# Edge weights in edge order beside the neighbour sum, and messages over pairs under plain and scaled masks

### What does this kernel compute?

```python
# layer 0: neighbour sum
neigh = jax.ops.segment_sum(node_feats[src], dst, num_segments=n)
# layer 1: weights of each edge, messages, and their sum
h = jax.nn.silu(edge_scalars @ fc_w1 * (1.0 / math.sqrt(NES))) * SILU_NORM      # 8 -> 64
w = h @ fc_w2 * (1.0 / math.sqrt(FCN))                                          # 64 -> 256
w_a, w_b, w_c, w_d = (w[:, :MUL], w[:, MUL:2 * MUL], w[:, 2 * MUL:3 * MUL], w[:, 3 * MUL:])
mid0 = w_a * xg0 * ea0
mid1 = w_b * jnp.einsum('euc,ec->eu', xg1, ea1) * INV_SQRT3
mid2 = (w_c * xg0)[:, :, None] * ea1[:, None, :]
mid3 = (w_d * ea0)[:, :, None] * xg1
agg = jax.ops.segment_sum(mids, edge_dst, num_segments=n)
```

### What does the change do?

The two layers that make an edge's weights move from the message stage into the neighbour sum. There they go through the edges in their order, in 52 groups of four blocks of 256: one transpose and four first-layer products a group, and one second-layer product of 512 columns a block, with a block-diagonal weight matrix. ScalarE scales two of the four weights by ea0 and stores 260 words an edge (weights and attributes) to DRAM through two buffers.

The message stage goes over the 232 pairs of the neighbour sum, two in a step, unrolled. It loads each pair's weights from DRAM and gathers by the indices kept from the pairing. VectorE makes only plain products. ScalarE makes three more masks per chunk of 128 edges, scaled by the three components of ea1. TensorE sums under four masks into one bank a pair: per chunk one product of 256 columns under the plain mask and three under the scaled ones, of 128 columns each, the first of the first chunk of 256. The tables of the former blocks, made by chained VectorE operations in the setup, go away. The constant ramp shrinks from 3,125 to 256 columns, and the normalised rows get their memory for each layer apart. Cut to its core:

```diff
-EB = 256
-NEB = (E + T * (EB - 1)) // EB
-SLOTS = 8
-NEB = -(-NEB // SLOTS) * SLOTS
+TAIL = 256
+LANES = 256
+WREC = D + 4
...
-            chain(dve.tensor_tensor(count_b[:, :], e.start[:, 1:T + 1], e.start[:, 0:T], ALU.subtract))
-            chain(dve.tensor_scalar(blk_y[:, :], count_b[:, :], 1.0 / EB, (EB - 1) / EB - 0.5 + 0.5 / EB, ALU.mult, ALU.add))
...
-            dve.tensor_copy(k.block_start[0:1, :], ps_table[:, 0, 0:NEB])
-            dve.tensor_copy(k.block_tile[0:1, :], ps_table[:, 1, 0:NEB])
+            chain(dve.tensor_copy(k.lane[:, :], ps_number[:, :]))
...
+            chain(dve.tensor_scalar(k.pair_start[0:1, :], block_row[0:1, 0:NPAIR], float(SB), None, ALU.mult))
...
-    RING, OB, ZB = 12, 4, 4
+    RING, OB, ZB, WB = 12, 4, 4, 2
+    QB = 4
+    NW = NB // QB
+    assert NW * QB == NB and NPAIR >= NB
...
+        rec = [ph.sb(f"rec{b}", [128, QB, KC, REC]) for b in range(3)]
+        attr_t = [ph.sb(f"attr_t{b}", [128, 128]) for b in range(2)]
+        hid = [ph.sb(f"hid{b}", [128, QB, 128]) for b in range(2)]
+        wide = [ph.sb(f"wide{b}", [128, QB, KC, WREC]) for b in range(2)]
...
+        ps_w = [ph.ps(f"w{b}", [128, KC, D]) for b in range(WB)]
...
+            for g in range(NW):
+                sp.wait_ge(w_kept, QB * (g + 1))
+                sp.dma_start(k.edge_w[g * QB * SB:(g + 1) * QB * SB, :].rearrange("(b p u) w -> p b (u w)", b=QB, u=KC),
+                             wide[g % 2][:, :, :, :].rearrange("p b u w -> p b (u w)")).then_inc(stored[g % 2], 16)
+                if g + 3 < NW:
+                    load(g + 3)
...
+            def turn(g):
+                pe.wait_ge(rec_in[g % 3], 16 * (g // 3 + 1))
+                if g >= 1:
+                    pe.wait_ge(kept, g)
+                pe.transpose(ps_t[:, :], rec[g % 3][:, :, :, :].rearrange("p b u w -> p (b u w)"), k.ident[:, :])\
+                  .then_inc(turned, 1)
+
+            def first_layer(g):
+                pe.wait_ge(kept, g + 1)
+                if g >= 1:
+                    pe.wait_ge(hid_made, g)
+                for b in range(QB):
+                    last = pe.matmul(ps_e[:, b, :], fc1[:, b, :], attr_t[g % 2][:, :],
+                                     start=True, stop=True)
+                last.then_inc(hid_sum, 1)
+
+            def second_layer(g, b):
+                q = g * QB + b
+                pe.wait_ge(hid_made, g + 1)
+                if q >= WB:
+                    pe.wait_ge(w_kept, q - WB + 1)
+                pe.matmul(ps_w[q % WB][:, :, :].rearrange("p u d -> p (u d)"), hid[g % 2][:, b, :],
+                          fc2[:, :, :, :].rearrange("p u k v -> p (u k v)"), start=True, stop=True).then_inc(w_sum, 1)
+
+            pe.wait_ge(fc_in, 16 * 10)
+            pe.wait_ge(fc2_made, 8)
+            turn(0)
+            turn(1)
+            first_layer(0)
...
+                g, b = n // QB, n % QB
+                if g < NW:
+                    if b == 0 and g + 2 < NW:
+                        turn(g + 2)
+                    if b == 2 and g + 1 < NW:
+                        first_layer(g + 1)
+                    second_layer(g, b)
...
+            def keep(g):
+                act.wait_ge(turned, g + 1)
+                act.activation(attr_t[g % 2][:, :], ps_t[:, :], ACT.Copy).then_inc(kept, 1)
+
+            def silu(g):
+                act.wait_ge(hid_sum, g + 1)
+                act.activation(hid[g % 2][:, :, :], ps_e[:, :, :], ACT.Silu, scale=1.0 / math.sqrt(8)).then_inc(hid_made, 1)
+
+            def keep_weights(g, b):
+                q = g * QB + b
+                to, r = wide[g % 2], rec[g % 3]
+                if b == 0:
+                    if g >= 2:
+                        act.wait_ge(stored[g % 2], 16 * (g // 2))
+                    act.activation(to[:, :, :, D:WREC], r[:, :, :, 9:13], ACT.Copy)
+                act.wait_ge(w_sum, q + 1)
+                for u in range(KC):
+                    act.activation(to[:, b, u, 0:128], ps_w[q % WB][:, u, 0:128], ACT.Copy, scale=r[:, b, u, 8:9])
+                act.activation(to[:, b, :, 128:D], ps_w[q % WB][:, :, 128:D], ACT.Copy).then_inc(w_kept, 1)
...
+            for g in range(NW):
+                for b in range(QB):
+                    keep_weights(g, b)
+                    if b == 0 and g + 2 < NW:
+                        keep(g + 2)
+                    if b == 2 and g + 1 < NW:
+                        silu(g + 1)
...
+    RS, MB, ZB = 4, 3, 8
+    CH = 2 * KC
+    NST = NPAIR // 2
     with Phase(nc, "msg") as ph:
+        w = ph.sb("w", [128, RS, CH, WREC])
+        got = ph.sb("got", [128, RS, CH, 4, MUL])
+        plain = [ph.sb(f"plain{b}", [128, CH, P]) for b in range(MB)]
+        scaled = [ph.sb(f"scaled{b}", [128, 3, CH, P]) for b in range(MB)]
+        prod = [ph.sb(f"prod{b}", [128, CH, 12, MUL]) for b in range(2)]
+        ps_z = [ph.ps(f"z{b}", [128, 8, MUL]) for b in range(ZB)]
+        w_in, got_in = ph.sems("w_in", RS), ph.sems("got_in", RS)
+        masked, scaled_made, made, summed, added, zeroed = (
+            ph.sem(x) for x in ("masked", "scaled_made", "made", "summed", "added", "zeroed"))
         block = ph.ctx.enter_context(nc.Block())
         @block.sync
         def _(sp):
+            for s in range(NST):
+                if s >= RS:
+                    sp.wait_ge(made, s - RS + 1)
+                    sp.wait_ge(scaled_made, s - RS + 1)
+                for h in range(2):
+                    n = 2 * s + h
+                    start = sp.value_load(k.pair_start[0:1, n:n + 1], min_val=0, max_val=(NB - 1) * SB)
+                    sp.dma_start(w[:, s % RS, KC * h:KC * h + KC, :].rearrange("p u w -> p (u w)"),
+                                 k.edge_w[ds(start, SB), :].rearrange("(p u) w -> p (u w)", u=KC)).then_inc(w_in[s % RS], 16)
         @block.gpsimd
         def _(pool):
+            for s in range(NST):
+                if s >= RS:
+                    pool.wait_ge(made, s - RS + 1)
+                for c in range(CH):
+                    n, u = 2 * s + c // KC, c % KC
+                    pool.indirect_dma_start(
+                        got[:, s % RS, c, :, :].rearrange("p k v -> p (k v)"), None, k.y_dram,
+                        bass.IndirectOffsetOnAxis(ap=k.pair_src[:, n, u:u + 1].bitcast(U32), axis=0)).then_inc(got_in[s % RS], 16)
+        @block.scalar
+        def _(act):
+            for s in range(NST):
+                act.wait_ge(masked, s + 1)
+                act.wait_ge(w_in[s % RS], 32 * (s // RS + 1))
+                if s >= MB:
+                    act.wait_ge(summed, s - MB + 1)
+                for c in range(CH):
+                    for x in range(3):
+                        last = act.activation(scaled[s % MB][:, x, c, :], plain[s % MB][:, c, :], ACT.Copy,
+                                              scale=w[:, s % RS, c, D + x:D + x + 1])
+                last.then_inc(scaled_made, 1)
         @block.tensor
         def _(pe):
+            pe.wait_ge(zeroed, 2)
+            for s in range(NST):
+                pe.wait_ge(scaled_made, s + 1)
+                pe.wait_ge(made, s + 1)
+                if s >= ZB // 2:
+                    pe.wait_ge(added, 1 + 2 * (s - ZB // 2 + 1))
+                mask, by, p = plain[s % MB], scaled[s % MB], prod[s % 2]
+                for h in range(2):
+                    z = ps_z[(2 * s + h) % ZB]
+                    for u in range(KC):
+                        c = KC * h + u
+                        pe.matmul(z[0:P, 0:4, :], mask[:, c, :], p[:, c, 0:4, :], start=(u == 0), stop=False)
+                    for x in range(3):
+                        for u in range(KC):
+                            c = KC * h + u
+                            if x == 0 and u == 0:
+                                last = pe.matmul(z[0:P, 4:8, :].rearrange("p (o k) v -> p o k v", o=2), by[:, x, c, :],
+                                                 p[:, c, 4:12, :].rearrange("p (o k) v -> p o k v", o=2)[:, :, 0:4:3, :],
+                                                 start=False, stop=False)
+                            else:
+                                last = pe.matmul(z[0:P, 4:6 + x:1 + x, :], by[:, x, c, :], p[:, c, 4 + x:8:3 - x, :],
+                                                 start=False, stop=(x == 2 and u == KC - 1))
                 last.then_inc(summed, 1)
         @block.vector
         def _(dve):
+            def mask(s):
+                if s >= MB:
+                    dve.wait_ge(summed, s - MB + 1)
+                dve.tensor_tensor(plain[s % MB][:, :, :], k.iota[:, 0:P].unsqueeze(1).to_broadcast([128, CH, P]),
+                                  k.pair_dst[:, 2 * s:2 * s + 2, :].rearrange("p n u -> p (n u)").unsqueeze(2)
+                                  .to_broadcast([128, CH, P]), ALU.is_equal).then_inc(masked, 1)
+            def products(s):
+                p = prod[s % 2]
+                y, v = got[:, s % RS, :, :, :], w[:, s % RS, :, 0:D].rearrange("p c (k v) -> p c k v", v=MUL)
```

(183 more changed lines are left out.)

108 lines of the change are left out of this document (10 added, 98 removed).

### What did one profiled run look like?

How to read it: one execution, slowest core, us unless ns; L and a number is a source line. 1 busy time by engine, 2 the same in 40 slices (tenths; PEclk the granted TensorE clock), 3 DMA queues, 4 the chain that set the end, 5 groups by cost and what they waited for, 6 DMA issues and landing times. The chain is left out here.

```text
span 2745.4 us, 41012 instructions
## 1 busy us (share of the span) xinstructions
PE 2051.8 (75%) x9596; PEld 1505.3 (55%) x9596; DVE 1332.3 (49%) x3326; ACT 943.7 (34%) x3343; POOL 1098.6 (40%) x1138
## 2 busy tenths in 40 slices
PE   0027777777779659994147999999999979969990
PEld 0014444444446649994145666666666665559990
DVE  3623333333322662222737999999999951031111
ACT  0000000000024403231335777777777744413330
POOL 0027777777710014552005666666666400012220
PEclk9956665666679559997578999999999989979995
DMA  2233333333310129995113333333333400035542
GB/s 76 77 115 105 105 105 105 105 105 106 105 41 0 55 94 313 353 350 185 48 47 86 88 89 89 87 90 89 88 89 87 63 28 19 19 127 185 176 151 97
DMA packets 212758, 298.00 MB, mean 109 GB/s; under 512 B 61031, under 2 KB 159117, under 8 KB 212234
## 3 DMA queue, kind: packets, MB, share of 16 engines
q0 software_dynamic: 53760, 146.87, 18.5%
q1 hardware_dynamic: 155392, 144.41, 16.5%
q10 hardware_dynamic: 3540, 5.96, 0.6%
HBM read 265.14 MB, written 32.00 MB: 108 GB/s over the span
## 5 line engine op out<-in xcount | busy, mean ns | idle before, releaser
L1764 POOL DMA_INDIRECT msg_got<-y_dram,msg_rec x464 | 450.2, 970 | 379.5 <-DMA msg_rec<-recs 254.4
L712 PE MATMUL sum_ps_sum<-sum_got,sum_onehot 128*125 128x256 f32 x928 | 420.0, 602 | 173.0 <-DMA sum_got<-xn_dram,pair_src 170.2
L701 POOL DMA_INDIRECT sum_got<-xn_dram,pair_src x464 | 445.9, 961 | 192.3 <-issue 139.8
L712 PEld LDWEIGHTS sum_ps_sum<-sum_got,sum_onehot 128*125 128x125 f32 x928 | 244.1, 290 | 348.4 <-issue 219.1
L1834 ACT ACTIVATE msg_part<-msg_got,msg_rec 128x64 f32<-128x64 f32 x1392 | 354.7, 332 | 2.6 <-DMA msg_got<-y_dram,msg_rec 2.6
L1260 POOL DMA_INDIRECT ffn_run_rows<-xn_dram,ffn_token x96 | 99.1, 1032 | 538.3 <-POOLq L77 263.7
L723 DVE TENSOR_TENSOR agg<-sum_ps_sum,agg 125x256 f32 x232 | 98.5, 425 | 381.8 <-PE sum_ps_sum L712 381.8
L1217 ACT ACTIVATE ffn_run_hid<-ffn_run_ps_h,cols 128x128 f32<-128x128 f32 x512 | 146.2, 369 | 389.1 <-PE ffn_run_ps_h L1166 389.1
L1786 PE MATMUL msg_ps_z<-msg_msg,msg_onehot_ea 128*125 128x256 f32 x928 | 261.8, 405 | 16.3 <-DVE msg_msg L1914 16.3
L1166 PEld LDWEIGHTS ffn_run_ps_h<-ffn_run_rows_t,ffn_run_w 128*128 128x128 f32 x2048 | 246.5, 194 | 8.1 <-DVE ffn_run_rows_t L1244 3.4
L1166 PE MATMUL ffn_run_ps_h<-ffn_run_rows_t,ffn_run_w 128*128 128x128 f32 x2048 | 247.7, 277 | 2.1 <-DVE ffn_run_rows_t L1244 2.1
(11 more groups left out here) (305 smaller groups left out, 2615.6 us busy)
## 6 DMA issues: line engine op xcount, KB each, us to landing
ffn_run_w<-in_L_ffn_w SPq DMA_DIRECT2D x128, 512.0 KB, 6.1
ffn_run_w<-in_L_ffn_Wd SPq DMA_DIRECT2D x32, 1024.0 KB, 5.5
xn_dram<-xn_sb SPq DMA_DIRECT2D x15, 625.0 KB
sum_got<-xn_dram,pair_src POOLq DMA_INDIRECT x464, 2.7
msg_got<-y_dram,msg_rec POOLq DMA_INDIRECT x464
ffn_combine_got<-ffn_results SPq DMA_DIRECT2D x10, 625.0 KB
msg_rec<-recs SPq DMA_DIRECT2D x232, 16.0 KB, 1.8
recs<-edges_rec SPq DMA_DIRECT2D x1, 3320.3 KB
```

The costliest lines, as they stand in the source:

```text
L701: pool.indirect_dma_start(got[:, n % RING, u, :], None, k.xn_dram, bass.IndirectOffsetOnAxis(ap=k.pair_src[:, n, u:u + 1].bitcast(U32), ax ...
L712: last = pe.matmul(ps_sum[n % ZB][0:P, :], onehot[n % OB][:, u, :], got[:, n % RING, u, :], start=(u == 0), stop=(u == KC - 1))
L1764: pool.indirect_dma_start(got[s][:, u, :, :].rearrange("p k v -> p (k v)"), None, k.y_dram, bass.IndirectOffsetOnAxis(ap=rec[s][:, u, SRC: ...
```

### How long did it take before?

| | before |
|---|---|
| median of three runs | 2,747.95 us |
| the profiled execution's own time | 2,747.25 us |
| span of its trace | 2,745.4 us |
| busy: TensorE matmul, VectorE, ScalarE, GpSimd | 75%, 49%, 34%, 40% |
| first and last mask product of the neighbour sum start at | 193.9 and 773.6 us |
| first and last mask product of the message stage start at | 1,463.6 and 2,193.4 us |
| read from and written to DRAM | 265 MB and 32 MB |

### Did it help?

The kernel now needs 7.1% more time.

The kernel became slower: 2,943.14 us median (2,940.13 to 2,945.27) against 2,747.66 us, 1.071 times the time before, 95% interval 1.0699 to 1.0722. The span of the profiled execution is 2,938.5 us, 193.1 us more than before.

| us | before | after | change |
|---|---|---|---|
| start to first mask product of the neighbour sum | 193.9 | 193.7 | -0.2 |
| neighbour sum, first to last | 579.7 | 850.8 | +271.1 |
| between the stages | 690.0 | 685.6 | -4.4 |
| message stage, first to last | 729.8 | 656.2 | -73.6 |
| to the end | 552.0 | 552.2 | +0.2 |

What follows compares the result with a forecast made beforehand. GpSimd's gathers were to pace both stages, 2.50 us a pair. Message stage -152, imperfect meshing +25, neighbour sum +12, setup -8 gave -123 us: 2,625 us, 8 in 10 between 2,590 and 2,690.

Steps and rivals of the forecast that it cites:

- The weights fit under GpSimd's pace in the neighbour sum, plus 12 us: Neighbour sum: TensorE's 1,184 columns a pair, 2.04 us, fit under GpSimd's 2.50 us; 12 us added for lapses and later start.
- the term of 12 us: Neighbour sum: 12 us added for TensorE's low granted clock (0.62), short lapses the twelve-pair ring carries, and a later start.
- The strongest way to slower: Neighbour sum: TensorE stays at 1.2 GHz, 4.1 us a pair; stage grows about 315 us, kernel near 2,930 us; slower 0.05.
- The message stage goes at GpSimd's pace, 581 us, plus 25: Message stage: two gathers at 2.50 us a pair, 232 pairs in 581 us instead of 733, with 25 us given back.
- the 25 us given back for imperfect meshing: Message stage: 25 us added because four engines within 8% mesh imperfectly and a two-pair stage fills and drains more slowly.
- Setup loses 8 us: Setup: some 35 small chained VectorE operations at 0.22 us each go away, saving about 8 us.

### Why was the prediction wrong?

The prediction was 2,625 us, 123 us faster than before; the kernel took 2,943 us, 195 us slower. The main cause is a load that comes too late in the neighbour sum: TensorE stands 5.7 us in front of each of 49 transposes for records whose load was issued only when the group before had ended, behind a store of 1,040 KB in the same queue. A group of four pairs took 16.0 us (198 pairs in 790 us), 5.6 of them this standing and 10.3 TensorE's work, where GpSimd's eight gathers need 10.1; the stage grew by 271 us. With a fourth record buffer, and nothing else changed, the stage took 583.6 us and the kernel 2,674.73 us, 2.7% faster than before the change and inside the range I had given. The 50 us that are left above 2,625 us are about what the message stage took above its forecast, 656 us instead of 606.

- **"The weights fit under GpSimd's pace in the neighbour sum, plus 12 us": the work fits, the schedule did not.** I added up columns (2.04 us a pair against 2.50 us for two gathers), and with four buffers this held: 448 us busy of 540, GpSimd in the lead, 4 us over the stage before. The step that failed is that I costed engines and not the new transfers, so that the term of 12 us measured 271. The diff had all that was needed: the last place where a record buffer is read, the point in the queue where its next load is issued, and the point in TensorE's order where the data are needed. The last two were all but the same moment: one load was issued at 608.35 us, and TensorE had stood at the transpose that needs it since 607.83.
- **The strongest way to slower, 2,930 us, came close in time by luck.** It had TensorE stay at 1.2 GHz through the neighbour sum, at 4.1 us a pair (for the 208 pairs with weights that would be some 330 us more, not the 315 given). The granted clock rose instead, from 0.62 of full speed to 0.82. What TensorE lost was mostly standing: 278 us of idle time are put down to a DMA. A smaller part is the clock. One group of the changed kernel, while TensorE stands, in the 3 us after that, and in the rest (busy us of PE, PEld, DVE, ACT, POOL; clock, DMA share, GB/s):

```profile
607.50:613.40 5.90, 0.33 (x2) 0.00 (x0) 0.84 (x2) 0.53 (x3) 2.83 (x3) 0.95 0.88 280
613.40:616.40 3.00, 2.99 (x6) 1.77 (x7) 0.00 (x0) 0.76 (x3) 0.00 (x0) 0.52 0.01 1
616.40:623.00 6.60, 6.51 (x29) 4.34 (x27) 2.53 (x6) 3.50 (x13) 4.65 (x5) 1.00 0.27 76
```

TensorE comes out of the stop at the lower of its two levels, 1.2 GHz (0.52 of full speed over those 3 us), and works at the higher one afterwards. With the load put ahead of the store the same work took 8.5 us a group at a clock of 0.96, here 10.3 us at 0.82. So of the 5.9 us by which a group exceeded GpSimd's 10.1, by estimate some 4 are the wait beyond the 1.6 us that TensorE had to spare, and 1.8 the clock. Both went with the stops: with four buffers the clock was 0.96.
- **What stood in front of the load counts nearly as much as when it was issued.** Put ahead of the store, the load landed in 2.2 us instead of 5.0, and the kernel took 2,694.9 us with three buffers. The Trainium skill, DMA: Bandwidth & Descriptors, section Queues, rings and completion order, says that each DMA engine takes descriptors in the order of its ring; this pair of landings agrees.
- **"The message stage goes at GpSimd's pace, 581 us, plus 25": the pacer was right, its price was not.** The stage took 656 us. I took 1.25 us a gather from the neighbour sum; here it was 1.42 us, and 464 times the 0.165 us between them are 77 us, about the 75 us between 581 and 656. So nothing of the 25 us given back for imperfect meshing was lost; the term that was mis-sized is the gather. The gathers are lengthened by VectorE. In the timeline of the changed kernel (GpSimd's gathers and VectorE's instructions):

```profile
1988.15 0.69 DVE L1872 TENSOR_TENSOR msg_prod<-msg_w,msg_got 128x512 f32<-128x512 f32 x1 [1.29 <-issue]
...
1988.46 1.20 POOL L1813 DMA_INDIRECT msg_got<-y_dram,pair_src  x1 [0.30 <-issue]
...
1988.76 0.95 DVE L1873 TENSOR_TENSOR msg_prod<-msg_w,msg_got 128x768 f32<-128x768 f32 x1
1989.63 0.95 DVE L1874 TENSOR_TENSOR msg_prod<-msg_w,msg_got 128x768 f32<-128x768 f32 x1
1989.97 1.43 POOL L1813 DMA_INDIRECT msg_got<-y_dram,pair_src  x1 [0.30 <-issue]
1990.50 1.52 DVE L1883 TENSOR_TENSOR agg<-msg_ps_z,agg 125x512 f32 x2
...
1991.70 0.95 POOL L1813 DMA_INDIRECT msg_got<-y_dram,pair_src  x1 [0.30 <-issue]
...
1991.93 0.67 DVE L1861 TENSOR_TENSOR msg_plain<-iota,pair_dst 128x500 f32<-128x500 f32 x1
...
1992.95 0.95 POOL L1813 DMA_INDIRECT msg_got<-y_dram,pair_src  x1 [0.30 <-issue]
...
1993.91 0.69 DVE L1872 TENSOR_TENSOR msg_prod<-msg_w,msg_got 128x512 f32<-128x512 f32 x1 [1.31 <-issue]
...
1994.20 1.22 POOL L1813 DMA_INDIRECT msg_got<-y_dram,pair_src  x1 [0.30 <-issue]
...
1994.52 0.95 DVE L1873 TENSOR_TENSOR msg_prod<-msg_w,msg_got 128x768 f32<-128x768 f32 x1
```

The gather that starts at 1,989.97 under a product that reads weights and features from SBUF and ends at 1,990.58 takes 1.43 us; the one at 1,994.20 under a product that ends at 1,994.60 takes 1.22 us; the ones at 1,991.70 and 1,992.95, with no such instruction running as they start, 0.95 us. So it is throughout: of the gathers in the timeline from 1,760 to 2,360 us, 214 start under a VectorE instruction with both inputs in SBUF (one of the three products, or the mask) and take 1.27 us in the mean, up to 1.74; the other 210 take 0.94 to 0.96 us, and 106 of these start under the sum into the tiles, which reads one operand from PSUM. With the weights read from a zeroed PSUM tile (the messages are then zero) 198 gathers between 1,760 and 2,300 us started under the products that read them, and took 0.94 to 0.96 us each; the mean of all was 972 ns and the stage took 591.6 us, beside 209 GB/s of DMA traffic. With the weights loaded for the first four steps only, and the products as they were, the traffic fell from 188 to 91 GB/s and gathers took 1,157 ns. So the operands' memory is the cause and traffic is not. The Trainium skill, SBUF — State Buffer, section Who interferes with whom, says that a VectorE instruction with two SBUF inputs contends with a GpSimd instruction that reads SBUF; these runs agree, with the indirect gather as that instruction. Before the change three of the four products read their weights from PSUM, and the gather took 967 ns in the message stage: moving the weights through DRAM into SBUF brought the contention with it.
- **"Setup loses 8 us": it lost next to nothing.** The chained operations were off the path. In the trace of before (DMA issues of the queue, the first and last of the operations taken out, and VectorE's next instruction):

```profile
132.43 0.32 SPq L452 DMA_DIRECT2D recs<-edges_rec  x1
...
133.41 0.19 DVE L541 TENSOR_TENSOR place_count_b<-tile_start 128x25 f32<-128x25 f32 x1
...
141.46 0.38 DVE L572 CAST block_tile<-place_ps_table 1x232 int32<-1x232 f32 x1
160.51 0.38 SPq L456 DMA_DIRECT2D recs<-place_tail  x1
...
162.45 0.18 DVE L638 TENSOR_SCALAR pair_at_b<-tile_start 128x26 f32<-128x26 f32 x1 [20.61 <-PEq L73]
```

They ran from 133.41 to 141.8 us beside a store of the records that was issued at 132.43 and held the next one until 160.51, and VectorE then stood for 20.61 us. After, the two stores are issued at 131.50 and 159.56, each 0.9 us earlier, and the first mask product of the neighbour sum starts 0.2 us earlier.

### What carries over to other kernels?

When work moves into a stage, list for each new transfer the instruction that frees its buffer, the queue position where it is issued and what stands in front of it, and the first instruction in program order that needs it; the buffers must cover landing time plus the consumer's own lookahead, here two groups ahead, so that three buffers left none for the load. A sum of busy times says what a stage can reach, not what it will. When operands of VectorE move from PSUM to SBUF while GpSimd issues gathers, take the gather's price from a run with that mix.

### What did the hardware show that I had not expected?

- A load of 64 KB (1,024 records of 64 bytes) landed in a median of 2.2 us ahead of a 1,040 KB store in the same queue, and in 5.0 us behind it.
- Gathers of 128 rows, 0.95 us otherwise, took up to 1.74 us when they started under a VectorE instruction with both inputs in SBUF. All 196 gathers of more than 1 us between 1,760 and 2,360 us end 0.81 to 0.83 us after the end of the instruction that they started under (1,991.40 against 1,990.58 in the example above).
- A wait of 2.5 us a group in front of an engine that has 1.6 us a group to spare (10.1 less 8.5) cost the stage 22 us in all over 49 of them, a wait of 5.7 us cost it 267. What a wait costs is what remains of it above the pacer's time; with the longer wait came the lower clock besides (10.3 us of work a group, not 8.5). Some was won back in the last 24 pairs, which have no weights to make: at the last scaled weights the two were 37 and 283 us behind the kernel with four buffers.
